# A decoder layer on one core: top-8 rounds, two ScalarE steps, a router copy and one downward product change places

## What was changed

VectorE: in the first pass of the loop over batches, rounds 3 and 4 of the second batch's top-8 rounds both stand ahead of the first gated product; before, round 3 came after the first gated product and rounds 4 and 5 after the second. ScalarE, ahead of the loop: value scaling, maxima copy, attended copy, gate copy is the new order, where it was gate copy, value scaling, attended copy, maxima copy. ScalarE, in the loop: the value scaling of batch b + 2 and the weighting of the similarities of batch b + 1 go behind the router's tanh, and for batch 2 the copy of the router's weights (`weights_of_tokens`) goes ahead of the first SiLU. TensorE: the downward products between the key scores follow a table, which has one more behind head 5 and one less behind head 15.

```diff
--- before.py
+++ after.py
@@ -715,10 +715,10 @@
             weights_out(NWG + 3)
             exponentials(0, 14, NH)
             weights_out(NWG + 4)
+            scale_qkv(1, 2)
+            maxima_out(1, 0)
+            attended(0, 1)
             gates_out()
-            scale_qkv(1, 2)
-            attended(0, 1)
-            maxima_out(1, 0)
             scale_wout()
 
             for b in range(B):
@@ -753,10 +753,6 @@
                         attention_across(b)
                         exponentials(b + 1, 4, 8)
                         tanh_sim(b + 1)
-                    if second:
-                        scale_qkv(b + 2, 2)
-                    if nxt:
-                        weigh_sim(b + 1)
                         exponentials(b + 1, 8, 12)
                         attended(b + 1, 0)
                         exponentials(b + 1, 12, NH)
@@ -767,10 +763,17 @@
                             full(act, ("u", b - 1, NP2 - 1))
                         act.copy(x2high[:, :, :], x2T[:, b % 2, :, :]).then_inc(xhigh_done, 1)
                     router_tanh(b)
+                    if second:
+                        scale_qkv(b + 2, 2)
                     if nxt:
                         attended(b + 1, 1)
+                    if nxt and not second:
+                        weights_of_tokens(b)
                     silus(b, 0)
-                    weights_of_tokens(b)
+                    if second or not nxt:
+                        weights_of_tokens(b)
+                    if nxt:
+                        weigh_sim(b + 1)
                 for f in range(1, NP2):
                     if b + 1 == SPLIT:
                         for n in range(NWG * (f - 1) // (NP2 - 1), NWG * f // (NP2 - 1)):
@@ -1121,7 +1124,7 @@
                 if second:
                     rounders(b + 2, 2)
                 if b == 0:
-                    topk_rounds(1, 2, cuts[2])
+                    topk_rounds(1, 2, 5)
                 if nxt and not second:
                     heads_out(b + 1)
 
@@ -1143,7 +1146,7 @@
                     elif nxt and f == 3:
                         residual1(b + 1)
                     if b == 0:
-                        topk_rounds(1, (3, 4, 6, 7, 8)[f], (4, 6, 7, 8, 9)[f])
+                        topk_rounds(1, (5, 5, 6, 7, 8)[f], (5, 6, 7, 8, 9)[f])
                     elif second and f + 1 < NP2:
                         topk_rounds(b + 1, cuts[2] + f, cuts[2] + f + 1)
             for t in range(QT):
@@ -1481,6 +1484,8 @@
             COVER = 3
             HELD = (2, 3)
             LAG = 3
+            UNDER = (0, 1, 1, 1, 0, 2, 1, 1, 0, 1, 1, 1, 0, 1, 1, 0)
+            assert COVER + sum(UNDER) + sum(HELD) == QT * NF
             for b in range(B):
                 nxt, second, before = b + 1 < B, b + 2 < B, b > 0
 
@@ -1490,9 +1495,9 @@
                     if nxt:
                         key_scores(b + 1, h)
                     if before:
-                        done = COVER if nxt else 0
-                        todo = QT * NF - done - sum(HELD)
-                        for m in range(done + todo * h // NH, done + todo * (h + 1) // NH):
+                        todo = QT * NF - sum(HELD)
+                        first, last = (COVER + sum(UNDER[:h]), COVER + sum(UNDER[:h + 1])) if nxt else (todo * h // NH, todo * (h + 1) // NH)
+                        for m in range(first, last):
                             experts_out(b - 1, m // NF, m % NF, m % NF + 1)
 
                 if b == 0:
```

## What the kernel has to compute

```python
x = layernorm(x + attn(x, W_qkv, W_out, b_out))        # 16 heads; q, k, v put on an fp8 grid
x = layernorm(x + xattn(ctx_512, x, Wq, Wk, gamma))
x = layernorm(x + ffn(x))                              # 8 experts, top 2, and a shared one

# xattn: a thresholded, symmetric adjacency instead of a second attention
sim = einsum('bhnd,bhmd->bnm', Q, K) / (sqrt(d) * H)
threshold = top_k(sim, int(256 * 0.3))[0][:, :, -1:]   # the 76th largest of each row
A = sigmoid(sim) * (sim >= threshold)
A = (A + swapaxes(A, -1, -2)) * 0.5
return (1 - g) * adj_raw + g * A                       # adj_raw is x, g = sigmoid(gamma_raw)

# ffn
x1 = silu(einsum('td,ehd->teh', xf, w_gate))
x3 = einsum('td,ehd->teh', xf, w_up)
expert_out = einsum('teh,edh->ted', x1 * x3, w_down)
routed = einsum('te,ted->td', comb, expert_out)        # comb: softmax over the top 2 scores
shared = silu(xf @ sh_gate.T) * (xf @ sh_up.T) @ sh_down.T
return routed + sigmoid(xf @ se_gate_w.T) * shared
```

## The kernel as it stood

| What | Value |
|---|---|
| median of three runs | 237.43 us |
| the profiled execution's own time | 237.15 us |
| its span | 235.3 us |
| TensorE matmuls, busy | 216.1 us (92%) |
| VectorE, busy | 183.9 us (78%) |
| ScalarE, busy | 119.0 us (51%) |
| GpSimd, busy | 94.6 us (40%) |
| one MAX8 / one MATCH_REPLACE8 of VectorE, mean (a round has two of each) | 413 ns / 408 ns |
| TensorE waiting between 84 and 108 us, all for VectorE's row maxima | 1.6 us, 3 times |
| TensorE waiting between 108 and 153 us, all for exponentials | 1.2 us, 2 times |
| TensorE waiting between 153 and 185 us, for exponentials / for the router copy | 1.2 us, 2 times / 1.1 us, once |
| granted TensorE clock, mean | 0.999 |

### One profiled run, no edit

The page is one execution under the profiler, slowest core; times in us unless marked ns, Lnnn a source line. Parts: engine busy times, 40 slices in busy tenths (PEclk is TensorE's granted clock), DMA queues, the critical chain, the costliest instruction groups (busy, mean ns, idle before and its releaser), DMA issues.

```text
span 235.3 us, 4072 instructions
## 1 busy us (share of the span) xinstructions
PE 216.1 (92%) x1380; PEld 157.7 (67%) x1380; DVE 183.9 (78%) x568; ACT 119.0 (51%) x211; POOL 94.6 (40%) x99
## 2 busy tenths in 40 slices
PE   7999997879989899799899999998998999999991
PEld 2554765736555568567656777875566999889980
DVE  6299689999989869999999889988965878562123
ACT  2444465789896871118965644667734411224100
POOL 8400037649045540432441526268292245122621
PEclk9999999999999999999999999999999999999999
DMA  4799100000000016000001060000000600006001
GB/s 136 248 356 307 62 8 14 24 0 3 0 3 5 19 29 202 0 0 3 1 24 28 0 221 29 0 1 0 3 0 20 207 22 1 3 24 223 4 0 45
DMA packets 12207, 13.39 MB, mean 57 GB/s; under 512 B 2445, under 2 KB 11418, under 8 KB 11674
## 3 DMA queue, kind: packets, MB, share of 16 engines
q1 hardware_dynamic: 12186, 13.13, 18.0%
HBM read 11.18 MB, written 1.09 MB: 52 GB/s over the span
## 4 chain that ended last, share of the span: by engine, by line
PE 45%; DVE 5%; ACT 4%; issue 3%; POOLq 0%; POOL 0%; ACTq 0%; DVEq 0%
PE MU L1319 11%; PE MG L1319 9%; PE MU L1332 4%; PE MG L1332 4%; PE AV L1276 3%; PE SA L1332 3%; PE ST L1261 3%; ACT wgu_expo_silu L636 2%; PE AV L1301 2%; PE SA L1242 2%; PE AV L1158 2%; DVE negm L898 2%; PE SA L1158 1%; PE AV L1352 1%; DVE work L823 1%
## 5 line engine op out<-in xcount | busy, mean ns | idle before, releaser
L470 POOL TENSOR_TENSOR wd_hid<-hid,cb 128x512 f32<-128x512 f32 x20 | 25.7, 1301 | 46.4 <-DMA cb<-comb_dram 25.2
L636 ACT ACTIVATE wgu_expo_silu<-ST,cexp 128x512 f32<-128x512 f32 x64 | 40.3, 687 | 8.0 <-PE ST L1261 8.0
L898 DVE TENSOR_REDUCE negm<-SA 128x2 f32<-128x512 f32 x64 | 41.0, 682 | 1.6 <-PE SA L1242 1.2
L664 ACT ACTIVATE wgu_expo_silu<-MG 128x512 f32<-128x512 f32 x20 | 12.0, 598 | 45.4 <-PE MG L1319 45.4
L417 POOL TENSOR_TENSOR qs<-qs,qm 128x512 f32<-128x512 f32 x11 | 14.0, 1272 | 48.7 <-DVE qm L869 39.5
L976 DVE TENSOR_TENSOR hid<-MU,wgu_expo_silu 128x512 f32<-128x512 f32 x20 | 13.8, 690 | 17.6 <-PE MU L1319 15.3
L1261 PE MATMUL ST<-qx,kmask 128*128 128x256 bf16 x128 | 23.0, 274 | 4.7 <-ACT wgu_expo_silu L636 2.8
L818 DVE MAX8 top<-work 128x8 f32<-128x256 f32 x72 | 26.7, 413 | 0.0
L823 DVE MATCH_REPLACE8 work<-top,work 128x256 f32<-128x256 f32 x64 | 25.7, 408 | 0.0
L447 POOL TENSOR_TENSOR rstd<-vare,halfneg 128x2 f32<-128x2 f32 (+1 forms) x16 | 10.2, 639 | 37.6 <-DVE vare L923 37.5
L1242 PE MATMUL SA<-kmask,qx 128*128 128x512 bf16 x64 | 21.9, 381 | 3.4 <-DVE negm L898 3.4
(11 more groups left out here) (212 smaller groups left out, 477.2 us busy)
## 6 DMA issues: line engine op xcount, KB each, us to landing
cb<-comb_dram SPq DMA_DIRECT2D x4, 1152.0 KB, 5.7
x_sb<-in_x_dram SPq DMA_DIRECT2D x2, 512.0 KB, 4.8
wgu_expo_silu<-in_L_ffn_w_gate_dram SPq DMA_DIRECT2D x1, 1024.0 KB, 8.7
wgu_expo_silu<-in_L_ffn_w_up_dram SPq DMA_DIRECT2D x1, 1024.0 KB, 8.7
wd_hid<-in_L_ffn_w_down_dram SPq DMA_DIRECT2D x2, 512.0 KB, 6.4
out_dram<-yo SPq DMA_DIRECT2D x8, 128.0 KB, 1.7
wqkv_avT_attn<-in_L_attn_W_qkv_dram SPq DMA_DIRECT2D x1, 512.0 KB, 5.1
kmask<-k SPq DMA_DIRECT2D x32, 16.0 KB, 1.8
```

What stands on the lines that cost most here:

```text
L470: pool.tensor_tensor(hid[:, 2 * f:2 * f + 2, :], hid1[:, n % RING, :, :], weight, ALU.mult).then_inc(hid_done, 1)
L636: release(act.activation(expo[:, h % ER, :, :], src[:, :].rearrange("p (t s) -> p t s", t=QT), ACT.Exp, scale=cexp[:, 0:1]), ("st", b, h))
L898: release(dve.tensor_reduce(negm[:, t, h:h + 2], src[:, :].rearrange("p (h s) -> p h s", h=2), AX.X, ALU.max, negate=True), ("s", b, i))
```

## A guess before measuring

TensorE's mostly dense stream was taken as the bound, so shortened waits count: 0.5 + 1.3 + 0.8 + 0.65 = 3.25 us, of which 3.1 was taken, giving 234.3 us, range 233.5 to 235.8.

## Measured

The edit saved 1.6% of the run time.

The kernel after the change takes 233.09 us in the median (232.91 to 233.83, six runs), the kernel before 237.16 us (236.42 to 237.48, six runs). The ratio is 0.9835, with a 95% interval of 0.9816 to 0.9854: 1.65% faster. The profiled execution after took 233.83 us, with a span of 232.0 us, where before it was 235.3 us.

A forecast was written before the change was run, and what follows sets the result against it.

The forecast's parts named there:

- the first head transposes wait for the maxima copy: At 66.15 us TensorE waits 1.02 us for the copy; moving it ahead ends this about 0.6 sooner, counted as 0.5 us.
- VectorE's idle time of 1.43 us ahead of the first gated product taken up by top-8 rounds: First batch's expert stage: one round of about 1.45 us leaves the stretch before 98 us, counted as 1.3 us gain.
- one downward product fill half of a wait of 0.86 us, twice: Key scores at 114.98 us and one batch later: a second downward product covers 0.43 us each, 0.8 us together.
- the router copy leave the queue behind SiLU and its table load: At 179.93 us TensorE waits 1.09 us for this copy; it goes once its transposes end, about 0.65 us sooner.
- two other moves on ScalarE: Similarity weighting and the other value scaling leave a place where ScalarE then idled 1.4 us; claimed to bring nothing.
- The feared way to slower: Late first gated product holds up the second's bank; VectorE falls behind 2.9 us against 2 us gains: 238.3 us; slower 0.04.
- the sum: Over the whole kernel, the gains add because TensorE is dense to the tail: 0.5 + 1.3 + 0.8 + 0.65 = 3.25 us.
- small losses: Unlocated deduction over the whole kernel: of the 3.25 us gain, 3.1 us was taken.

## Review

### Why the prediction missed its range, with the right mechanism

The main cause of the gain: TensorE, which is busy nearly without a break, stood still for another engine at five places that the change touches, and each of those waits now ends sooner. Between two fixed instructions, near 35 and 205 us, the program takes 172.80 us before and 169.31 us after, 3.49 us less. Putting one part back at a time costs 1.35 us (the two top-8 rounds ahead of the first gated product), 0.70 us (the maxima copy ahead of the attended copy), 0.90 us (the downward product moved from head 15 to head 5, in two batches) and 0.57 us (the router copy ahead of SiLU). That sums to 3.52 us against 3.49 us. With one part put back, the waits of TensorE at the places of the other parts stay as they are, to 0.01 us. So the parts are independent, and together they are the whole of the change in this stretch. The medians of the first comparison differ by 4.07 us; the 0.58 us beyond the 3.49 us do not show in this stretch, and are taken up below.

Step by step:

- The prediction had the first head transposes wait for the maxima copy and gave this 0.5 us. The mechanism was right; the term was too small, by 0.20 us: with that copy alone put back the stretch grows by 0.70 us. The term was sized by VectorE's idle time ahead of its reciprocal of the same transposes, the first row below (0.51 us, the kernel before). The second row is the kernel after. Counted from the fixed instruction near 35 us, the transposes start 0.86 us sooner and the reciprocal 0.67 us sooner, and VectorE has no idle time left ahead of it.

```profile
66.82 0.26 DVE L930 RECIPROCAL rsum<-AV 128x16 f32<-128x16 f32 x1 [0.51 <-PE AV L1158]
```

```profile
66.30 0.25 DVE L933 RECIPROCAL rsum<-AV 128x16 f32<-128x16 f32 x1
```

- It had VectorE's idle time of 1.43 us ahead of the first gated product taken up by top-8 rounds, and gave this 1.3 us. With the rounds put back, 1.35 us are lost. Two rounds more now stand ahead of that product: one fills the idle time, and for the other the product starts 1.35 us later than with the rounds put back (52.49 against 51.14 us behind the fixed instruction near 35 us; the prediction said some 1.6 us). The next gated product, at 92.26 us, waits only for TensorE.
- It had one downward product fill half of a wait of 0.86 us, twice, for 0.8 us: 0.90 us measured, and both waits are 0.43 us.
- It had the router copy leave the queue behind SiLU and its table load, for 0.65 us: 0.57 us measured. The table load of 1.28 us was not removed; it moved to where TensorE has other work. The Trainium skill, in "ScalarE activation tables: per-element evaluation and per-set limits", section "What a function is on this engine", puts a change between sets of functions at one load of 1283 ns; the trace agrees, with 1.28 us and SiLU right behind it.
- It gave nothing to two other moves on ScalarE, of the value scaling and of the weighting of the similarities. With these two alone made to the kernel before, the ratio is 0.9989 (0.9978 to 1.0000), and ScalarE's idle time there goes from 1.40 to 2.72 us.
- The feared way to slower, VectorE falling behind by both rounds, did not come: VectorE is idle for 0.82 us ahead of the second gated product, so it is level again within one pair of experts.

The step that failed is the sum. Its term for the maxima copy was 0.5 us where 0.70 us were measured, all its terms together (3.25 us) were 0.24 us below the 3.49 us, and another 0.15 us were taken off "for small losses", of which there were none. That is 0.39 us of the miss of 1.2 us. Another 0.27 us is the starting point: the sum was taken from 237.43 us, the median of three runs, and six runs gave 237.16 us. With the right sum of 3.49 us the forecast would have been 233.94 us, still above the 233.09 us measured.

The last 0.58 us shows in the changed stretch of neither traced execution of the kernel after. In the eight profiles the first fixed instruction comes between 34.78 and 35.77 us, in a part that was never edited. The profiled execution of the kernel after, at 233.83 us, was the longest of its six. From the first fixed instruction to its end it takes 196.4 us (a span of 232.0 us less 35.60 us). The five others have spans of 231.1 to 231.5 us; if they took the same 196.4 us, they reached that instruction at 34.7 to 35.1 us. That is an estimate: these executions left no trace, so that a short start made the median low is argued and not shown. Timed again, the same program took 233.57 us, 3.64 us below the kernel before, and was equal between the two fixed instructions to 0.05 us. That second time lies inside the predicted range of 233.5 to 235.8 us, so that it was partly chance on which side of the lower bound the measurement fell. The bound allowed 0.7 us beyond the sum (237.43 less 3.25 is 234.18 us) and had no room for a start that differs by up to 1 us.

### What to carry to other kernels

Where one engine is nearly dense, list its idle places with what ended each, and for each ask which earlier instruction on the releasing engine could have gone later, or which of its own work could go into the gap; four unrelated moves, each priced by putting it back, added up to the whole within 0.03 us here, and the terms read from the waits ahead of the change came to within 0.24 us of it. Where a copy stands behind another one that waits, swap them: the one that is ready costs nothing in the gap. To price parts below one per cent, compare the distance between two fixed instructions and not the whole time. Take the sum of the waits without a deduction for losses unless a later wait can be named that takes them back.

### What the runs showed of the hardware

The start of the kernel is not the same from one execution to the next. The nine matmuls of 512 columns on constant data took 3.62 us in one profiled execution and 4.02 us in the seven others, and what follows drew apart further, to 0.98 us at the transposes of x (7.52 against 8.50 us). From there to the transposes of the value maxima near 35 us all eight profiled executions take 27.26 or 27.27 us, so the whole spread arises in the first 8.5 us. The profile's granted clock reads 1.00 in the first 6 us of the shortest start and of one of the longest, so that column does not tell them apart. The Trainium skill, in "TensorE: Matmul & The Clock Gate", section "What's actually happening", says that the number of matmuls that run slow at the start of one and the same kernel varies from run to run. The rows bear this out: equal matmuls at the start take different times, while from near 35 to near 205 us two executions of the changed kernel agree to 0.05 us.
